# The C product of a state-space scan, four channel chunks or two per instruction

## What was changed

`weigh` multiplies two chunks instead of four. The product of chunks 0 and 1 of a state is issued right behind the scan of its chunk 2, that of chunks 2 and 3 behind the scan of chunk 0 of the next state. The counts of `hc_done` double, and TensorE's waits follow: an `add` waits for its own pair, the spread of the next state for the second pair of the one before. The load of B waits for the carry of a state instead of its product.

```diff
                 def load_b(n, q, row, freed):
                     if not (isinstance(n, int) and n == 0 and q < 2):
-                        sp.wait_ge(hc_done, freed)
+                        sp.wait_ge(carry_done, freed)
...
                         if c == 0 and st:
-                            pe.wait_ge(hc_done, n * DS + st)
+                            pe.wait_ge(hc_done, n * 2 * DS + 2 * st)
                             self.spread_c(n, v, st)
...
                     def add(self, n, k):
                         st, c = k // CH, k % CH
-                        pe.wait_ge(hc_done, n * DS + st + 1)
+                        pe.wait_ge(hc_done, n * 2 * DS + 2 * st + c // 2 + 1)
...
                     def finish(self, n, v, more):
-                        pe.wait_ge(hc_done, n * DS + DS)
+                        pe.wait_ge(hc_done, n * 2 * DS + 2 * DS)
...
                         if c == 0 and st:
-                            self.weigh(n, st - 1)
-
-                    def weigh(self, n, st):
-                        r = st * CH % RING
-                        dve.wait_ge(scan_done, n * UNITS + st * CH + CH + RING)
+                            self.weigh(n, st - 1, 1)
+                        elif c == 2:
+                            self.weigh(n, st, 0)
+
+                    def weigh(self, n, st, pair):
+                        k = st * CH + 2 * pair
+                        r = k % RING
+                        dve.wait_ge(scan_done, n * UNITS + k + 2 + RING)
                         dve.wait_ge(c_filled, n * DS + st + 1)
-                        dve.wait_ge(add_done, n * UNITS + st * CH + CH)
-                        dve.tensor_tensor(hc[:, r:r + CH], h[:, r:r + CH], c_ps[:].unsqueeze(1).broadcast_to([P, CH, SEG]),
+                        dve.wait_ge(add_done, n * UNITS + k + 2)
+                        dve.tensor_tensor(hc[:, r:r + 2], h[:, r:r + 2], c_ps[:].unsqueeze(1).broadcast_to([P, 2, SEG]),
                                           ALU.mult).then_inc(hc_done, 1)
                     def finish(self, n, v, more):
-                        self.weigh(n, DS - 1)
+                        self.weigh(n, DS - 1, 1)
```

## The computation

```python
A_bar = jnp.exp(delta[..., None] * A)                       # decay
Bx = delta[..., None] * B_in[:, :, None, :] * xc[..., None]  # drive
def step(h, ins):
    a_t, bx_t, c_t, xc_t = ins
    h = a_t * h + bx_t
    y_t = jnp.einsum('bds,bs->bd', h, c_t) + D_param * xc_t
    return (h, y_t)
y = jnp.swapaxes(ys, 0, 1) * _silu(z)
return y @ W_out
```

## Baseline

| what | value |
|---|---|
| time, median of 3 (lowest to highest) | 3260.88 us (3256.96 to 3265.1) |
| profiled execution: time / span | 3259.73 us / 3257.9 us |
| TensorE matmul, VectorE, ScalarE, GpSimd busy | 2473.0, 2212.6, 1484.6, 902.9 us |
| scan (L1516), 448 recorded | 549.2 us, 1266 ns each |
| C product (L1526), 128 of 128x2048 | 289.4 us, 2261 ns each |
| decay (L1427), 512 | 350.0 us, 690 ns each |
| drive (L1608), 512 | 648.8 us, 1295 ns each |

### Profiler output for the unedited kernel

The page is one execution under the profiler, slowest core; times in us unless marked ns, Lnnn a source line. Parts: engine busy times, 40 slices in busy tenths (PEclk is TensorE's granted clock), DMA queues, the critical chain, the costliest instruction groups (busy, mean ns, idle before and its releaser), DMA issues. The chain is left out here.

```text
span 3257.9 us, 38270 instructions
## 1 busy us (share of the span) xinstructions
PE 2473.0 (76%) x11290; PEld 1166.2 (36%) x11291; DVE 2212.6 (68%) x2499; ACT 1484.6 (46%) x2579; POOL 902.9 (28%) x709
## 2 busy tenths in 40 slices
PE   7479998999999682699944477677767768674787
PEld 4123332333332162466631123233232323232455
DVE  1677776777773052122243799998999999996786
ACT  3026666666667510122212555554555454542443
POOL 3000000000000002100030556656565656572554
PEclk9569999999999886899976789897888888887899
DMA  5930321132000196101153000101011110111010
GB/s 182 161 147 8 41 38 23 23 38 32 14 12 15 44 263 207 55 29 32 32 168 122 18 33 33 52 33 39 33 39 43 42 46 26 39 52 47 20 39 33
DMA packets 133833, 191.74 MB, mean 59 GB/s; under 512 B 34202, under 2 KB 101274, under 8 KB 128554
## 3 DMA queue, kind: packets, MB, share of 16 engines
q1 hardware_dynamic: 124562, 160.99, 19.3%
q10 hardware_dynamic: 6032, 20.37, 1.6%
q0 software_dynamic: 3072, 8.39, 0.8%
HBM read 134.40 MB, written 55.31 MB: 58 GB/s over the span
## 5 line engine op out<-in xcount | busy, mean ns | idle before, releaser
L435 DVE TENSOR_REDUCE att_mx<-att_mx_ps 128x1 f32<-128x1024 f32 (+5 forms) x704 | 662.9, 978 | 238.7 <-PE att_mx_ps L315 157.4
L400 ACT ACTIVATE att_prob<-att_st_ps 128x512 f32<-128x512 f32 (+3 forms) x1280 | 602.8, 536 | 416.4 <-PE att_st_ps L315 254.9
L1608 POOL TENSOR_TENSOR ssm_drive<-ssm_du,ssm_b_sb 128x512 f32<-128x512 f32 x512 | 648.8, 1295 | 332.6 <-DVE ssm_h L1516 332.5
L1427 ACT ACTIVATE ssm_decay<-ssm_delta,ssm_a_neg 128x512 f32<-128x512 f32 x512 | 350.0, 690 | 506.1 <-DVE ssm_h L1516 505.0
L1516 DVE TENSOR_TENSOR_SCAN ssm_h<-ssm_decay,ssm_carry,ssm_drive 128x512 f32<-128x512 f32 x448 | 549.2, 1266 | 40.5 <-ACT ssm_decay L1427 36.3
L1347 PE MATMUL ssm_y_ps<-ssm_hc,all_ident_f 128*128 128x512 f32 x1024 | 549.5, 687 | 0.4 <-DVE ssm_hc L1526 0.4
L328 PE MATMUL att_mx_ps<-att_ka,att_qa 96*128 96x512 bf16 (+3 forms) x1280 | 383.8, 376 | 89.1 <-DVE att_mx L435 47.2
L346 PE MATMUL att_st_ps<-att_qa,att_ka 99*128 99x512 bf16 (+3 forms) x1280 | 391.7, 352 | 26.5 <-ACT att_prob L400 12.3
L771 POOL DMA_INDIRECT sorted_rows<-all_x,all_pos x32 | 31.0, 968 | 1206.8 <-issue 1206.8
L1347 PEld LDWEIGHTS ssm_y_ps<-ssm_hc,all_ident_f 128*128 128x128 f32 x1024 | 232.7, 228 | 261.6 <-issue 254.0
L359 PE MATMUL att_acc_ps<-att_prob,att_va 128*32 128x512 f32 (+3 forms) x2560 | 298.4, 540 | 0.0
(11 more groups left out here) (207 smaller groups left out, 2826.1 us busy)
## 6 DMA issues: line engine op xcount, KB each, us to landing
ssm_b_sb<-b_rows SPq DMA_DIRECT2D x32, 1024.0 KB, 4.8
att_qa<-qk_parts SPq DMA_DIRECT2D x48, 256.0 KB, 10.1
moe_w<-in_ew ACTq DMA_DIRECT2D x1, 8192.0 KB, 23.4
ctx_rows<-att_num SPq DMA_DIRECT2D x32, 256.0 KB, 2.0
wo_num<-ctx_rows SPq DMA_DIRECT2D x8, 1024.0 KB, 7.2
wo_inv<-inv_rows SPq DMA_DIRECT2D x32, 256.0 KB, 9.5
moe_w<-in_ew SPq DMA_DIRECT2D x1, 8192.0 KB, 40.6
sorted_rows<-all_zero ACTq DMA_DIRECT2D x5, 1024.0 KB, 28.1
```

The costliest lines, as they stand in the source:

```text
L400: act.activation(prob[:, e % PRING, c0:SEG], st_ps[:, e % 3, c0:SEG], ACT.Exp, scale=HD ** -0.5).then_inc(exp_done, 1)
L435: dve.tensor_reduce(mx[:, heads[0]:heads[-1] + 1, i, int(t0 > 0)], src, AX.X, ALU.max).then_inc(mx_read, 1)
L1427: act.activation(decay[:, k % DRING], delta[v][:, c], ACT.Exp, scale=a_neg[:, c, st:st + 1]).then_inc(decay_done, 1)
L1608: pool.tensor_tensor(drive[:, k % RING], du[v][:, c], b_sb[:, st % BRING], ALU.mult).then_inc(drive_done, 1)
```

## Timing with the edit

Slower: a run takes 2.2% more time than it did.

The changed kernel took 3329.36 us (median of 4 runs, 3328.75 to 3334.43) against 3260.65 us before (median of 4 as well): 1.0215 times as long, 95% interval 1.0203 to 1.0227, or 68.7 us more. The profiled execution took 3329.64 us, with a span of 3327.8 us.

What follows compares the result with a forecast made beforehand. The prediction took VectorE to set the pace in the scan stage, so time added there, busy or waiting, moves the kernel's end. Its terms, 10 + 24 + 8 - 6 = 36 us, gave 3297 us, range 3274 to 3316.

Steps and rivals of the forecast that it cites:

- The direction: Whole kernel: slower by over 0.3%, chance 0.85; within 0.3%, 0.09; faster by over 0.3%, 0.06.
- the late spread: Scan stage: C's spread, needed two scans after the previous product instead of four, comes late behind Z; 24 us.
- the size of a wait behind Z: Four places per segment in seven segments: VectorE waits 0.85 us each for the spread, 28 x 0.85 = 24 us.
- The delta projections: Scan stage, TensorE: a chain similar to that of the Z projection, perhaps 8 us more.
- The decay: Scan stage: of 43 us VectorE lost waiting for the decay, only 6 us are given back.
- The fixed part of 128 more instructions: VectorE in the scan stage: a pair of half products costs 0.08 us more than one whole, 10 us in all.
- strongest way to the other side: Spread in time, half the decay waits gone: near 3250 us; chance of faster by over 0.3% put at 0.06.

## Afterwards

### Why the prediction was right in direction and wrong in size

**Main cause.** The kernel became 68.7 us slower (3260.65 to 3329.36) because splitting the product makes VectorE ask two scans earlier for the spread of C (the small matmul that puts a state's row of C on all partitions), while on TensorE, which runs its matmuls in order, the spread stands behind projections that wait for ScalarE. VectorE, the engine that sets the pace, stood 83.8 us waiting for the spread, in 40 waits that did not exist before. Of these, 56.5 us lay behind the Z projections, and at least 33 of them came from TensorE running Z at half its clock after an idle stretch. Issuing the Z projections behind the spread instead brought the time to 3277.3 us, and moving two of the four delta projections of a segment as well brought it to 3266.5.

**The direction and the late spread: right.** The prediction forecast 3297 us (3274 to 3316), slower, mainly from a wait at four places per segment, where Z stands ahead of the spread. That is where 27 of the 40 waits are.

**The step that failed: the size of a wait behind Z.** It was put at 0.85 us, 24 us over 28 places; it measured 56.5 us over 27. The estimate took Z from one example of before, 1.98 us at full clock, and kept that length for the changed kernel. In the changed kernel Z took 3.18 us on average: TensorE stood idle 2.98 us ahead of Z instead of 2.17, and Z then ran wholly or partly at 1.2 GHz (in one place 3.68 us, with a granted clock of 0.51 up to the spread). With eight matmuls of zeros run in front of that idle stretch, Z came back to 2.13 us and these waits to 23.5 us, while the time fell from 3329.4 to 3308.9 us. At 19 places the wait then was 0.72 us, near the 0.85 of the prediction: the order was priced well, and the clock, at least 33 us of waits, was left out. That the 23.5 us so nearly meets the predicted 24 is in part luck, since six of these Z projections were still slow. Even the kernel before had a warning in it: its 28 Z projections averaged 2.30 us, and 10 of them took 2.4 us or more, so the chosen example was one of the 18 fast ones.

**The delta projections: too small.** Put at 8 us, they measured 27.4 us in 13 waits. A segment has two places where a delta projection stands ahead of a spread. At the first of them the wait is 2.51 or 2.52 us in six of the seven segments, and the projection took 2.07 us there, where most others took 1.12. In the kernel before, too, it took 2.07 us at that place in all seven segments, so this length could be read beforehand.

**The decay: too small on the other side.** The prediction gave back 6 us of the 43.3 us that VectorE had waited for the decay; 18.6 us went. Much of that is a shift: once VectorE stops earlier, for the spread, the decay is there when it comes. With the delta projections moved behind the spread, the decay waits came back from 24.7 to 38.0 us. The two terms should have been taken as one: predicted 8 - 6 = 2 us, measured 27.4 - 18.6 = 9 us.

**The fixed part of 128 more instructions: a little too large.** Put at 10 us. With both halves issued where the single product stood, the kernel took 3266.1 us, and the kernel before 3260.9 on the same chip, so 5 us (2 to 10 by the interval).

**Left out.** VectorE's waits for the output projection rose from 9.1 to 15.4 us, and the convolution's three steps became shorter (3.40 to 3.19 us on average, 6 us over the 28 of the stage); neither was tested. Together: 83.8 for the spread, 5 for the split, 6 for the output projection, 1 more for the drive, less 18.6 for the decay and 6 for the convolution, is 71 us; the stage, from its first to its last spread, grew by 72.4.

**The prediction's strongest way to the other side** was that the spread comes in time and the evener spacing takes away half of the decay waits, for 3250 us. With the spread in time (Z and two delta projections moved behind it) the decay waits fell by only 5 us, from 43.3 to 38.0, and the split kernel ended at 3266.5 us, 1.0016 times the kernel before (1.0006 to 1.0025). So the half products gained nothing by themselves either.

### What to carry to other kernels

When an instruction is cut up so that its first part runs earlier, look up when each of its inputs is ready now, not only when the instruction runs: slack of four units that nobody saw becomes slack of two. An in-order engine hands on every wait in front of the producer, so put the small matmul that the pacing engine needs ahead of the large one that waits for a third engine. And price a matmul that follows a wait over all its occurrences and at both clocks, since the wait itself can change which clock it gets.

### What the runs showed of the hardware

The idle time right ahead of a matmul does not by itself tell its clock. Before the change, three Z projections after 2.80 us of idle time took 1.98 or 1.99 us at full clock; one of them, with the unbroken work and the idle time ahead of it (start and end us, length, busy us and count of PE, PEld, DVE, ACT, POOL, the granted clock of TensorE, the share and GB/s of the DMA):

```profile
2005.38:2012.73 7.35, 7.35 (x17) 3.05 (x17) 7.28 (x8) 2.78 (x5) 4.17 (x3) 1.00 0.01 2
2012.73:2015.53 2.80, 0.00 (x1) 0.00 (x0) 2.80 (x2) 1.88 (x3) 1.27 (x1) 1.00 0.00 0
2015.53:2017.35 1.82, 1.82 (x4) 0.78 (x5) 1.82 (x3) 0.38 (x1) 0.33 (x1) 1.00 0.00 0
```

After the change, one behind only 2.50 us of idle time, where TensorE had worked 3.10 of the last 5.60 us, ran at a granted clock of 0.54 (0.51 up to the spread). What decides it exactly, no run here shows.

Matmuls whose weights are all zero counted as work: with eight of them per place (53 us of recorded busy time in all) the Z projections behind them took under 2.0 us, as at full clock, at 22 of 28 places, against 1 of 28 without them.

A fixed cost read from the mean recorded durations is too high: with the split alone, 256 half products of 1201 ns make 307.5 us against 289.4 for 128 whole ones, 18 us more, but the time grew by 5 us (2 to 10). Where records overlap, such a sum counts the time twice.
